# Weight loads put in another order, and a part of the last chunk's output made by DMAs that add

### What does this kernel compute?

```python
x = x + _layernorm(einsum('bsi,oi->bso', _layernorm(x), weight) + bias)     # "A"
# "F", with h = _layernorm(x):
logits = h @ W_router.T                       # 8 experts, the best 2, weights w
lora_out = einsum('ter,eor,te->to', einsum('td,erd->ter', h, lora_A), lora_B, w) * 2.0
x = x + _layernorm(h @ W_base.T + b_base + lora_out)
```

### Which lines change?

The loads of TILE_X stand behind those of the first two tail blocks in GpSimd's queue, and no longer ahead of them. Of the eight quads of chunk 3, quads 0 and 1 (features 0 to 1023) are handled in another way: in stage 2 their y is stored into the output instead of yd, and is not read back; at the end VectorE subtracts and multiplies, and a DMA of GpSimd's queue adds the bf16 product to the f32 output in DRAM, in half A and in half B. The reads of y that are left move as well: of y3, groups 4 to 7 are all issued at the first step of chunk 3 alone, and groups 8 to 15 as before.

```diff
+BY_DMA = (0, 1)
...
-        if h == 0 and oc == TAIL_BLOCKS[0]:
+        if h == 0 and oc == TAIL_BLOCKS[2]:
             for b, kh in TILE_X:
-                j = i + TAIL_BLOCKS.index(b)
+                j = i - 2 + TAIL_BLOCKS.index(b)
                 at[(j, kh)] = kept[(b, kh)] = len(loads)
...
         def y3_at(ls):
-            return [g for g in range(NG)
-                    if ls == (END2 + 1 + 2 * g if g < 8 else END2 + 22 + (g - 8) // 2)]
+            return [g for g in range(2 * len(BY_DMA), NG)
+                    if ls == (END2 if g < 8 else END2 + 22 + (g - 8) // 2)]
...
             def end_mul(q, h, sub_at):
                 v.wait_ge(v_self, sub_at)
+                if q in BY_DMA:
+                    v.tensor_mul(end_z(q, h), end_z(q, h), wide(ib[1], h)).then_inc(zq_ok, 1)
+                    return None
                 held(v.tensor_mul(end_z(q, h), end_z(q, h), wide(ib[1], h)))
                 return count[0]
...
-                    end_add(q, h, mul_at)
+                    if mul_at is not None:
+                        end_add(q, h, mul_at)
...
+            for k in range(NX):
+                g.wait_ge(xr_out[k], 16 * USED_2[k])
+            for h in range(2):
+                for n, q in enumerate(BY_DMA):
+                    g.wait_ge(zq_ok, h * len(BY_DMA) + n + 1)
+                    g.dma_start(quad(outd[3, q], h), quad(U[1][:, q * 4 * C:(q + 1) * 4 * C], h),
+                                accum_op=ALU.add).then_inc(o_add, 16)
...
-                tgt = yd[c, g] if s < 3 else outd[c, g // 2, :, (g % 2) * G2:(g % 2 + 1) * G2]
+                tgt = outd[c, g // 2, :, (g % 2) * G2:(g % 2 + 1) * G2]
+                if s < 3 and not (c == 3 and g // 2 in BY_DMA):
+                    tgt = yd[c, g]
...
-                for q in range(NG // 2):
-                    y.wait_ge(y3_ok, h * (NG // 2) + q + 1)
+                for q in range(len(BY_DMA), NG // 2):
+                    y.wait_ge(y3_ok, h * (NG // 2 - len(BY_DMA)) + q - len(BY_DMA) + 1)
                     y.dma_start(quad(outd[3, q], h),
                                 quad(y3_quad(q), h)).then_inc(o_out, 16)
...
-            y.wait_ge(o_out, 16 * NG)
+            y.wait_ge(o_out, 16 * (NG - 2 * len(BY_DMA)))
+            y.wait_ge(o_add, 32 * len(BY_DMA))
```

More of the change, by code:

```diff
@@ L292, in build_nc @@
         y3_ok = sem("y3_ok")
+        zq_ok = sem("zq_ok")
+        o_add = sem("o_add")
         o_out = sem("o_out")
```

### What does the profiler show before the change?

The page is one execution under the profiler, slowest core; times in us unless marked ns, Lnnn a source line. Parts: engine busy times, 40 slices in busy tenths (PEclk is TensorE's granted clock), DMA queues, the critical chain, the costliest instruction groups (busy, mean ns, idle before and its releaser), DMA issues.

```text
span 1960.7 us, 26707 instructions; the slowest of 8 cores (1953.8 to 1960.7 us)
## 1 busy us (share of the span) xinstructions
PE 1894.2 (97%) x9514; PEld 884.3 (45%) x9514; DVE 1021.5 (52%) x1510; ACT 557.2 (28%) x799; POOL 192.4 (10%) x368
## 2 busy tenths in 40 slices
PE   6999999999999999999999999999999999999964
PEld 2444444444444444445444444444544444444443
DVE  0674446656355557645245556756425544455307
ACT  3523223322333333331143343333121111121111
POOL 3001111110000000001000000000000011101110
PEclk9999999999999999999999999999999999999987
DMA  9969999987799989979689999999659999989965
GB/s 151 171 108 160 150 156 152 141 137 123 154 222 212 226 178 221 233 166 139 131 213 246 247 234 253 251 238 227 151 162 247 259 281 281 301 223 283 309 209 194
DMA packets 125780, 399.01 MB, mean 204 GB/s; under 512 B 13872, under 2 KB 22064, under 8 KB 125024
## 3 DMA queue, kind: packets, MB, share of 16 engines
q0 software_dynamic: 49376, 192.14, 54.3%
q1 hardware_dynamic: 76272, 205.16, 35.2%
HBM read 405.18 MB, written 126.88 MB: 271 GB/s over the span
## 4 chain that ended last, share of the span: by engine, by line
PE 92%; DMA 6%; issue 1%; DVE 1%; POOL 0%; ACT 0%; DVEq 0%; SPq 0%; ACTq 0%; POOLq 0%
PE P_ L655 82%; DMA out<-xr_ 3%; PE P_ L541 3%; PE psE_ L655 2%; DMA U_<-xT 1%; DMA w_<-wsF 1%; PE P_ L667 1%; PE P_ L623 1%; DMA xr_<-yd 1%; PE psM_ L532 1%; PE psM_ L675 1%; PE psE_ L534 1%; PE psE_ L609 0%; PE psM_ L609 0%; PE psE_ L503 0%
## 5 line engine op out<-in xcount | busy, mean ns | idle before, releaser
L655 PE MATMUL P_<-U_,w_ 128*128 128x512 bf16 (+1 forms) x7712 | 1665.9, 376 | 20.3 <-DMA w_<-wsF 20.3
L655 PEld LDWEIGHTS P_<-U_,w_ 128*128 128x128 bf16 x7712 | 754.5, 98 | 908.9 <-issue 24.0
L745 DVE TENSOR_TENSOR accS_<-accS_,Z_ 128x512 f32<-128x512 f32 x186 | 128.2, 689 | 323.1 <-ACT sqe_ L1050 323.1
L1049 ACT ACTIVATE Z_<-P_,bis 128x512 bf16<-128x512 f32 x190 | 129.8, 683 | 417.2 <-PE P_ L655 308.3
L1050 ACT ACTIVATE sqe_<-P_,bis 128x512 bf16<-128x512 f32 (+1 forms) x260 | 174.6, 672 | 0.0
L1104 ACT CAST U_<-xr_ 128x1024 bf16<-128x1024 f32 x64 | 67.0, 1047 | 347.9 <-DVE xr_ L806 347.9
L759 DVE TENSOR_TENSOR accQ_<-accQ_,sqe_ 128x512 f32<-128x512 f32 x242 | 165.4, 684 | 0.0
L1049 ACT ACTIVATE U_<-P_,bis 128x512 bf16<-128x512 f32 (+1 forms) x70 | 45.5, 651 | 387.6 <-PE P_ L667 385.2
L801 DVE TENSOR_TENSOR zr_<-zr_,mb_ 128x1024 bf16<-128x1024 bf16 x96 | 66.1, 688 | 166.0 <-DMA zr_<-zd 164.5
L1152 POOL DMA_DIRECT2D w_<-wA x120 | 64.2, 543 | 826.2 <-PE P_ L655 689.1
L806 DVE TENSOR_TENSOR xr_<-xr_,zr_ 128x1024 f32<-128x1024 f32 x84 | 102.9, 1225 | 14.9 <-DVE zr_ L803 14.9
(11 more groups left out here) (121 smaller groups left out, 767.5 us busy)
## 6 DMA issues: line engine op xcount, KB each, us to landing
w_<-wA POOLq DMA_DIRECT2D x120, 512.0 KB, 8.6
w_<-wsF POOLq DMA_DIRECT2D x61, 544.0 KB, 11.0
xr_<-xT SPq DMA_DIRECT2D x64, 512.0 KB, 10.3
yd<-xr_ SPq DMA_DIRECT2D x64, 512.0 KB, 8.0
w_<-wsF POOLq DMA_DIRECT2D x62, 512.0 KB, 11.5
zd<-Z_ SPq DMA_DIRECT2D x96, 256.0 KB, 10.0
zr_<-zd SPq DMA_DIRECT2D x96, 256.0 KB, 11.5
U_<-xT POOLq DMA_DIRECT2D x32, 512.0 KB, 24.6
```

Of the source, the lines that this page charges most:

```text
L655: m = t.matmul(tgt[:, cs], wt[:, q * 128:(q + 1) * 128], col(U[c], k)[:, cs], start=(k == 0), stop=(k == KT - 1 and kind != "F"))
L745: held(v.tensor_add(tgt, tgt, src))
L1049: a.activation(z[:, cs], bank(n)[:, cs], AF.Identity, bias=b)
```

### What were the times without the change?

| what | value |
|---|---|
| time, median of 3 | 1961.31 us (1960.98 to 1999.52) |
| the profiled execution: its time, its span | 1962.27 us, 1960.7 us |
| spans of the 8 cores | 1953.8 to 1960.7 us |
| PE (TensorE matmul) busy | 1894.2 us, 97% of the span |
| DVE (VectorE) busy | 1021.5 us, 52% |
| DMA moved | 399.01 MB, mean 204 GB/s |
| TensorE idle before L655, waiting for weights from wsF | 20.3 us |

### What was predicted before the run?

TensorE was taken to set the time up to the last stretch, where it waits for late weights while DMA engines run full. 1961.3 - 13 - 2 = about 1946, taken as 1947 us for collisions, range 1938 to 1958.

### What happened to the run time?

Run time stayed within half a per cent, down by 0.47%.

| | before | after |
|---|---|---|
| time, median of all runs | 1961.44 us (6 runs) | 1952.26 us (6 runs) |
| time, median of the undisturbed runs | 1961.31 us (5 runs) | 1951.74 us (5 runs) |
| ratio of the undisturbed runs | | 0.9953, 95% interval 0.994 to 0.9965 |
| the profiled execution: time, span | 1962.27, 1960.7 us | 1951.65, 1950.1 us |
| spans of the 8 cores | 1953.8 to 1960.7 us | 1942.5 to 1950.1 us |

The kernel became 9.2 us faster (0.5%); the two profiled executions differ by 10.6 us. Runs in which the cores of one die were disturbed (up to 2242 us) are left out of every ratio and of the medians of the experiments.

A forecast was written before the change was run, and what follows sets the result against it.

The forecast's parts named there:

- the 13 us that the third half block was to start earlier: Tail of chunk 3: the third half block starts near 1881 us instead of 1894.4, its load landing in about 12 us, not 25.8.
- the reordering: GpSimd's weight queue, tail of chunk 3: third half block's load has four 0.52 MB loads fewer ahead, 6.8 us at 309 GB/s.
- The stores pushed back by 3 us: Tail of chunk 3: the four weight loads issued early push the stores back by about 3 us.
- The four reads that are gone, 6.8 us,: Full DMA stretch before the third half block: four 0.52 MB reads of y are gone, saving another 6.8 us.
- From there the halves are pure TensorE work as before: From the third half block's start on, TensorE runs the halves as before; no time gained or lost.
- The end, 2 us,: End of the kernel: two adds of 1.23 us leave VectorE's last row of work, some 2 us more gained.
- The rival, that the adding DMAs come last,: End of kernel: adding DMAs several times slower than stores land last and delay them, about 1968 us; no separate chance given.

### Why was the prediction right in size and where it was wrong?

The time lay in the range: 1947 us (1938 to 1958) was predicted, 1952.3 us was measured, 9.2 us less than before against 14 predicted. Part of that is luck. Of the 13 us that the third half block was to start earlier, 6.8 were to come from the reordering, which gave almost nothing, and the early reads of y, which had no term, stood in for some 4 of them. (A half block is one of the last six blocks of chunk 3 for 256 tokens; the third is the third of half A, and from its start TensorE runs through.)

**Main cause of the gain.** From 1750 to 1895 us the DMA engines were busy 0.99 of the time, and TensorE stood still for weights of the last six blocks of chunk 3. The kernel became faster because fewer bytes lay in that full stretch: four reads of y (2.1 MB) are not made, and the four after them went ahead of it, into a gap near 1745 us, where the engines had moved 154 GB/s and now move 297. In those 145 us the engines moved 42.3 MB before and 38.8 after. The third half block's start came 10.8 us earlier on the slowest core (1894.4 to 1883.65), and 12.4 us at the median of the 8 cores. With the new order alone it came 0.8 us earlier, with 42.5 MB moved; with the four reads left out as well another 5.9 (40.7 MB); with the early reads another 4.1 (38.8 MB). At the median core the three are 1.3, 3.4 and 7.7, so the division between the two kinds of reads is known to a few us only. An estimate from the bytes gives the size: the 3.5 MB less are 11.3 us at the 309 GB/s of the stretch from 1870 to 1880 us.

**The step that failed: the reordering.** The prediction said that the third half block's first load still waits for ring tiles, that four weight loads would no longer lie ahead of it, and that this is worth 6.8 us. With the order alone changed the kernel took 1.0011 of the time before (0.9998 to 1.0024), and the load in question 26.5 us instead of 25.8. With the order alone put back, the changed kernel kept its whole gain (0.995). The mistake was to count loads "ahead in the queue": the four loads did go earlier, but into the same full engines, so the bytes to be moved before the third half block's weight were the same. What changed is only which half block waits: the first for 11.5 to 16 us, or the third for 9 to 19 us.

**The stores pushed back by 3 us** were part of that step and did not appear either: with the order alone changed, SyncE had issued the last of them by 1846.7 us, against 1847.5 before. And in the kernel after, the loads into ring tiles went out from 1862.10 us on, right behind the load in front of them and without a wait for a store, as the stores had been issued by 1836 us.

**The four reads that are gone, 6.8 us,** was right in kind and somewhat too large: between the two kernels that differ in them and in the adds, which are issued only behind that point, the third half block came 5.9 us earlier on the slowest core and 3.4 us at the median core.

**What was left out: the early reads.** The diff moves groups 4 to 7 to one step. I gave them no term. With them at their old places the kernel took 1956.1 us instead of 1951.7, 4.4 us more. In the kernel before SyncE issued them from 1835 us on, inside the full stretch; now it does from 1734 us on. The stretch from 1740 to 1750 us, DMA share 0.53, was there to be seen in the trace before.

**"From there the halves are pure TensorE work as before"** missed 1.9 us. From the third half block's start to TensorE's last matmul 38.8 us passed before (1894.4 to 1933.2) and 40.7 after (1883.65 to 1924.4). The granted clock in the stop was 0.50 of full speed, the lower of the two levels (1.2 GHz), and the first 16 matmuls behind it took 3.57 us instead of 1.91. The kernel before had the same slow 16 at the first half block, where another wait for weights followed and covered them. In the changed kernel with the last eight reads of y held back and the old order of the loads there was no stop, the clock stayed at 1.00 and the slow group was gone. The Trainium skill, "TensorE: Matmul & The Clock Gate", Part 1, says that an idle engine falls to 1.2 GHz; the trace agrees, with 0.50 from 1880 to 1884 us in the runs with a stop there.

**The end, 2 us,** was right: VectorE's last row of subtract, multiply and add took 19.4 us before (1937.6 to 1957.0) and 17.55 after (1928.8 to 1946.3), 1.9 us less, where two adds of 1.23 us would be 2.5. An add overlaps its neighbours a little: a quad takes 2.34 us with it and 1.39 without (one multiplication to the next, 1929.59 to 1930.98), 0.95 less, twice. From the end of the row to the end of the span 3.7 us pass before and 3.8 after.

**The rival, that the adding DMAs come last,** did not happen. Those of half B were issued at 1930.8 and 1932.2 us and landed at most 8.5 us later, while the last store was issued at 1946.4.

The sum of the profiled executions closes: 10.8 - 1.9 + 1.9 = 10.8 us, against 10.6 between the spans.

**What this says of the wait that is left.** With 4.2 MB of y reads (groups 8 to 15) held back until the second half block was done, the changed kernel took 1945.8 us instead of 1951.7; with the old order of the weight loads as well, 1939.7 us, and no wait for weights was left on its slowest core. So part of the wait that was left came from these reads, and only with them out of the way did the order count: with the old one the loads into ring tiles went out from 1847 us on, in a half-idle stretch, and with the new one only from 1861 us on. The Trainium skill, "DMA: Bandwidth & Descriptors", "Queues, rings and completion order", says that each DMA engine goes round between the queues that have work for it, packet by packet. The trace agrees: SyncE's reads of y, none of which VectorE adds before 1916 us, and GpSimd's weights, which TensorE waits for, advanced side by side; in the kernel before, from 1840 to 1897 us, SyncE's queue had 47.7% and GpSimd's 48.2% of the engines' time.

### What carries over to other kernels?

Where the DMA engines are full, count the bytes that must move before the first transfer that somebody waits for, and not the places in a queue: reordering within a full stretch only chose who waits here. Look for transfers of any queue in that stretch that are needed later, or that would fit in a gap ahead of it. In this kernel the order of issue counted only when the engines had slack, and then a load whose tile is free should not stand behind one whose tile is not. And price a moved stop with the slow matmuls behind it, 1.9 us here, which another wait may have covered until now. Where a gain is told apart by the start of one step, look at all cores: the slowest one and the median one divided it differently here.

### What did the runs show of the hardware?

The cost of a DMA that adds bf16 to f32 in DRAM was not known to me. Queues of the kernel before from 1937 to 1961 us, and of the kernel after from 1928 to 1951 us (packets, MB, share of 16 engines; then the issues: KB each, median us to landing).

```profile
q1 hardware_dynamic: 4224, 4.19, 51.2%
...
out<-U_ SPq DMA_DIRECT2D x8, 512.0 KB, 3.3
```

```profile
q1 hardware_dynamic: 3168, 3.15, 39.7%
q0 software_dynamic: 1056, 1.05, 33.0%
...
out<-U_ SPq DMA_DIRECT2D x6, 512.0 KB, 4.5
out<-U_ POOLq DMA_DIRECT2D x2, 512.0 KB, 7.7
```

Two adding DMAs took 33.0% of the engines' time in 23 us, 3.8 us of all 16 engines each (0.330 x 23 / 2); six stores with the same number of bytes in DRAM took 39.7%, 1.5 us each, as the eight of the kernel before did. An adding DMA costs 2.5 times a store, and the stores beside it land later (4.5 us instead of 3.3, as a median). Here the row of VectorE, 2.34 us for a quad, was slow enough to hide it.
